# A decoder layer with experts on one core: larger runs for the expert loads, softmax sums spread by one product, the causal mask on halves, and new orders of work

**Trace summary.** The page is one execution under the profiler, slowest core; times in us unless marked ns, Lnnn a source line. Parts: engine busy times, 40 slices in busy tenths (PEclk is TensorE's granted clock), DMA queues, the critical chain, the costliest instruction groups (busy, mean ns, idle before and its releaser), DMA issues.

```text
span 2209.3 us, 33260 instructions
## 1 busy us (share of the span) xinstructions
PE 1914.6 (87%) x10336; PEld 1102.9 (50%) x10336; DVE 1190.2 (54%) x2817; ACT 983.6 (45%) x2353; POOL 449.0 (20%) x446
## 2 busy tenths in 40 slices
PE   4999999999999999999899989999999988735660
PEld 2355545564555545554555455635564545534540
DVE  4446662667366645665466636673667356313335
ACT  1546343653466255625463446444653456112223
POOL 2030033001400051005100320023001400154455
PEclk8699989999999999989999999999999999879995
DMA  8046012110212020202030112012120201059987
GB/s 218 1 155 189 25 50 77 38 40 22 86 40 58 1 106 33 53 14 103 26 61 15 65 62 53 25 40 87 33 46 13 94 15 44 15 174 222 216 200 247
DMA packets 83331, 169.18 MB, mean 77 GB/s; under 512 B 15504, under 2 KB 41360, under 8 KB 82512
## 3 DMA queue, kind: packets, MB, share of 16 engines
q1 hardware_dynamic: 58288, 101.50, 17.0%
q0 software_dynamic: 24864, 65.46, 9.7%
HBM read 82.33 MB, written 84.31 MB: 75 GB/s over the span
## 4 chain that ended last, share of the span: by engine, by line
PE 72%; DMA 9%; DVE 7%; issue 5%; ACT 4%; POOL 2%; SPq 0%; DVEq 0%; ACTq 0%; POOLq 0%
PE G L789 33%; DMA sum<-xT,idx_add 8%; PE T L931 7%; PE G L939 6%; PE S L921 6%; PE T L854 6%; PE S L830 4%; PE S L844 4%; ACT pT L482 2%; PE G L868 2%; PE S L916 1%; DVE negmax L1296 1%; PE G L862 1%; POOL slots L714 1%; DVE negmax L1171 1%
## 5 line engine op out<-in xcount | busy, mean ns | idle before, releaser
L1296 DVE TENSOR_REDUCE negmax<-S 128x1 f32<-128x512 f32 x512 | 324.5, 684 | 133.8 <-PE S L830 131.2
L1101 ACT ACTIVATE pT<-S 128x512 f32<-128x512 f32 x512 | 272.6, 604 | 230.6 <-PE S L844 229.0
L714 POOL DMA_INDIRECT slots<-x2s,rows x256 | 246.8, 964 | 361.6 <-DVE rows L1264 286.0
L1056 ACT ACTIVATE probs<-S,negmax 128x128 f32<-128x128 f32 (+3 forms) x512 | 265.9, 529 | 107.3 <-DVE negmax L1171 106.2
L1171 DVE TENSOR_REDUCE negmax<-S 128x2 f32<-128x256 f32 (+3 forms) x256 | 209.7, 819 | 89.6 <-PE S L921 89.4
L691 POOL TENSOR_SCALAR varps<-mv 128x4 f32<-128x4 f32 x16 | 3.6, 227 | 1194.3 <-DVE mv L1193 1194.3
L931 PE MATMUL T<-ident,probs 128*128 128x128 f32 x1280 | 191.9, 281 | 34.8 <-DVE probs L1180 16.0
L931 PEld LDWEIGHTS T<-ident,probs 128*128 128x128 f32 x1280 | 144.0, 142 | 123.8 <-issue 72.0
L482 ACT COPY pT<-T 128x512 f32<-128x512 f32 (+2 forms) x192 | 153.6, 800 | 113.1 <-PE T L931 112.3
L921 PE MATMUL S<-k2s,parts 64*128 64x128 f32 (+3 forms) x1536 | 187.5, 349 | 0.0
L1180 DVE TENSOR_SCALAR probs<-probs,rrow 128x128 f32<-128x128 f32 (+3 forms) x512 | 179.1, 392 | 9.1
(11 more groups left out here) (167 smaller groups left out, 2463.4 us busy)
## 6 DMA issues: line engine op xcount, KB each, us to landing
cross_w<-in_expert_w_dram SPq DMA_DIRECT2D x64, 384.0 KB, 4.3
slots<-zero POOLq DMA_DIRECT2D x8, 1284.0 KB, 29.5
v2s<-slots SPq DMA_DIRECT2D x64, 160.5 KB, 3.4
q_parts<-q1parts SPq DMA_DIRECT2D x32, 256.0 KB, 2.3
k1st<-k_parts SPq DMA_DIRECT2D x48, 128.0 KB, 4.4
q1st<-q_parts SPq DMA_DIRECT2D x96, 64.0 KB, 5.0
parts<-q_parts SPq DMA_DIRECT2D x96, 64.0 KB, 2.2
xT<-in_x_turned_dram SPq DMA_DIRECT2D x8, 512.0 KB, 4.3
```

The lines of the kernel that those rows point to most:

```text
L714: pool.indirect_dma_start(out=slots, out_offset=bass.IndirectOffsetOnAxis(ap=rows[:, t * TOPK + j:t * TOPK + j + 1], axis=0), in_=x2s[:, t ...
L1056: nc.scalar.activation(probs[:, n % 3, j, 0:w], s_slot(at, "S2", n)[:, j, 0:w], ACT.Exp, bias=negmax[:, n % 4, j:j + 1], accum_out=rowsum[ ...
L1101: nc.scalar.activation(p1[:, i // 2, 2 * (i % 2) + j, :], s_slot(at, "X", n)[:, j, :], ACT.Exp).then_inc(s_sem(at, "X", n, j), 1)
L1296: nc.vector.tensor_reduce(negmax1[:, g % 2, j, i % 2, i // 2:i // 2 + 1], s_slot(at, "M", n)[:, j, :], AX_X, ALU.max, negate=True).then_in ...
```

**Old kernel.**

- median of 3 runs: 2213.96 us (2205.66 to 2215.82)
- the profiled execution: 2211.02 us, span 2209.3 us
- TensorE busy (share of the span): 1914.6 us (87%)
- VectorE busy: 1190.2 us (54%)
- ScalarE busy: 983.6 us (45%)
- GpSimd busy: 449.0 us (20%)
- DMA: 169.18 MB, mean 77 GB/s

**Task.**

```python
def _L0_attn_ref(x, ...):                # 16 query heads of 16, 4 key/value heads
    ...
    attn = jax.nn.softmax(scores / SCALE, axis=-1)
    out = jnp.einsum('bghns,bhsd->bghnd', attn, v)
    ...
def _L0_xattn_ref(query_input, key_input, ...):   # 16 heads of 64
    ...
    scores = jnp.where(causal[None, None, :, :], scores, -jnp.inf)
    pattern = jax.nn.softmax(scores, axis=-1)
    ...
def _L0_ffn_ref(hidden_states, ...):     # TOP_K = 8 of E = 64, CAPACITY = 128
    shared = _silu(gu[:, :Is]) * gu[:, Is:] @ shared_down_w
    shared = shared * jax.nn.sigmoid(x @ shared_gate_w)
    probs = jax.nn.softmax(logits, axis=-1)
    w, idx = jax.lax.top_k(probs, TOP_K)
    w = w / jnp.sum(w, axis=-1, keepdims=True)
    ...
    buf = jnp.zeros((E, CAPACITY + 1, H), x.dtype).at[e_flat, slot].set(x[tok])
    gu_e = jnp.einsum('ech,ehf->ecf', buf, expert_gate_up_w)
    act = _silu(gu_e[..., :I]) * gu_e[..., I:]
    out_e = jnp.einsum('eci,eih->ech', act, expert_down_w)
    y = out_e[e_flat, slot] * w_flat[:, None]
    ...
x = _layernorm(x + _L0_attn_ref(x, ...))
x = _layernorm(x + _L0_xattn_ref(x, ctx_1024, ctx_1024, ...))
x = _layernorm(x + _L0_ffn_ref(x, ...))
```

**Change tried.**

- The rows of all experts lie token-slot by token-slot in DRAM (row = rank x 64 + expert), so that four experts load in one DMA with runs of 5 KB. Weights load in pairs, runs of 6 KB, with room for 16 experts; the weights 8 to 15 are loaded into `pT` once the last stage has read it. The ranks need fewer steps on VectorE.
- SM goes. RS is one product with a constant matrix that writes each head's sum to its 32 rows; VectorE takes 1/x of all 128x512 and multiplies.
- The mask, one product with 128 rows for each head, becomes two with 64 rows.
- In the first stage the keys come first, V2 stands earlier, and the large cross-attention weights are loaded between the maxima's stores. The loop's and the last stage's orders are new; in the last stage rank stands ahead of the shared part.
- In the tail GpSimd adds every second sequence, and VectorE takes over two small steps.

```diff
-EU = 8
+EU = 16
+XU = 8
+XG = 4
...
-HEAD = [("q1", 0), ("q1", 1), ("k1", 0), ("v1", 0)]
+HEAD = [("k1", 0), ("q1", 0), ("q1", 1), ("v1", 0)]
...
+    t = HEAD + [("V2", n) for n in range(4)]
+    t += self_attention_timeline(0, {AHEAD - 1: [("V2", n) for n in range(4, 8)]}, {})
+    return t + first_norm(engine, [("K2", 0), ("K2", 1)])
...
-            def load_weights(n, s):
-                sp.dma_start(we[:, s, :, :], e_w[bass.ds(n, 1)].rearrange("o p (c n) -> p (o c) n", c=DC + 1)).then_inc(we_in[s], 16)
+            def load_weights(pair, s):
+                sp.dma_start(pair_of_weights(s), e_w[bass.ds(pair, 1)].rearrange("o p n -> p (o n)")).then_inc(we_in[s // 2], 16)
 
             def load_tokens(n, s):
-                sp.dma_start(xg[:, s, :], slots[bass.ds(n * CAP, CAP), :]).then_inc(xg_in[s], 16)
+                sp.dma_start(xg[:, s:s + XG, :], slots[0:SLOTS, :].rearrange("(p e) n -> p e n", e=E)[:, bass.ds(n, XG), :]
+                             ).then_inc(xg_in[s // XG], 16)
...
+            load_weights(0, 0)
             g_written(sp, LAST, "K2", UNITS - 1)
             g_written(sp, LAST, "Q2", UNITS - 1)
-            for s in range(2, EU):
-                load_weights(s, s)
+            for s in range(2, 8, 2):
+                load_weights(s // 2, s)
+            g_written(sp, LAST, "PV2", UNITS - 1)
+            for s in range(8, EU, 2):
+                load_weights(s // 2, s)
...
-                elif kind == "SM":
+                elif kind == "RS":
+
                     pe.wait_ge(z_copied, at.after * KV1 + n + 1)
-                    dst = bank(at, "SM", n)
-                    for t in range(NT):
-                        i = nc.tensor.matmul(dst[:, 4 * t:4 * t + 4], zT[:, n, t * P:(t + 1) * P], sum_rows[:], start=True, stop=True)
-                    i.then_inc(g_ready, 1)
-                elif kind == "RS":
-
-                    dst = bank(at, "RS", n, ("SM", n))
-                    for t in range(NT):
-                        i = nc.tensor.matmul(dst[:, t * P:(t + 1) * P],
-                                             rwide[:, t * P:(t + 1) * P],
-                                             ident[:], start=True, stop=True)
-                    i.then_inc(g_ready, 1)
+                    nc.tensor.matmul(bank(at, "RS", n), sum_of_head[:], zT[:, n, :], start=True, stop=True).then_inc(g_ready, 1)
...
-                        nc.tensor.matmul(banks[j][:, qt * P:w], identb[:], maskb[:], start=True, stop=False,
+                        nc.tensor.matmul(banks[j][:, qt * P:w], identh[rows, 0, :], maskh[rows, 0, :], start=True, stop=False,
+                                         skip_group_check=True)
+                    for j in range(2):
+                        rows = slice(64 * j, 64 * j + HD2)
+                        nc.tensor.matmul(banks[j][:, qt * P + 64:w], identh[rows, 1, :], maskh[rows, 1, 64:P], start=False, stop=False,
                                          skip_group_check=True)
...
-                elif kind == "SM":
-                    g_written(v, at, "SM", n)
-                    nc.vector.reciprocal(rsum1[:], g_bank(at, "SM", n)[:, 0:4 * NT]).then_inc(rsum1_done, 1)
-                    v.wait_ge(rsum1_done, at.after * KV1 + n + 1)
-                    nc.vector.tensor_copy(rwide.rearrange("p (s o) -> p s o", o=32),
-                                          rsum1[:].rearrange("p (s o) -> p s o", o=1).to_broadcast([P, 4 * NT, 32])).then_inc(g_sem(at, "SM", n), 1)
                 elif kind == "RS":
                     g_written(v, at, "RS", n)
-                    nc.vector.tensor_tensor(zT[:, n, :], g_bank(at, "RS", n), zT[:, n, :], ALU.mult).then_inc(z_divided, 1)
-                    v.wait_ge(z_divided, at.after * KV1 + n + 1)
+                    if n >= 1:
+                        v.wait_ge(z_divided, at.after * KV1 + n)
+                    nc.vector.reciprocal(rwide, g_bank(at, "RS", n)).then_inc(rsum1_done, 1)
+                    v.wait_ge(rsum1_done, at.after * KV1 + n + 1)
                     v.sem_inc(g_sem(at, "RS", n), 1)
+                    nc.vector.tensor_tensor(zT[:, n, :], rwide, zT[:, n, :], ALU.mult).then_inc(z_divided, 1)
...
             for b in range(B):
-                v.wait_ge(f_in[b], 32)
-                nc.vector.tensor_tensor(fin[b], fin[b], fin1[b], ALU.add).then_inc(f_sum, 1)
-                v.wait_ge(f_sum, b + 1)
+                if b % 2 == 0:
+                    v.wait_ge(f_in[b], 32)
+                    nc.vector.tensor_tensor(fin[b], fin[b], fin1[b], ALU.add).then_inc(f_sum[0], 1)
+                v.wait_ge(f_sum[b % 2], b // 2 + 1)
```

More of the change, by code:

```diff
@@ L32 @@
 SLOTS = E * CAP
-DROPPED = 2 * SLOTS
+LAST_ROW = 200000
 EPS = 1e-5
@@ L69, in self_attention_timeline @@
         if i == 2 * NT - 1:
-            later += [(x + 3, ("E1", g)), (x + 5, ("SM", g)), (x + 7, ("RS", g))]
+            later += [(x + 3, ("E1", g)), (x + 5, ("RS", g))]
         order += beside_x.get(x, [])
     last = KV1 - 1
-    assert {event for _, event in later} == {("PV1", (last, NT - 1)), ("E1", last), ("SM", last), ("RS", last)}
-    return order + [("PV1", (last, NT - 1)), ("E1", last)] + beside_x.get("E1", []) + [("SM", last), ("RS", last)]
+    assert {event for _, event in later} == {("PV1", (last, NT - 1)), ("E1", last), ("RS", last)}
+    return order + [("PV1", (last, NT - 1)), ("E1", last)] + beside_x.get("E1", []) + [("RS", last)]
 def first_norm(engine, fill):
@@ L132 @@
[L132 to L136, removed]
@@ new lines @@
+    q1:0 T2:7 Q2:3 S2:9 S2:10 PV2:1 T2:9 S2:11 T2:10 q1:1 K2:4 S2:12 T2:11 S2:13 Q2:4 S2:14 S2:15 PV2:2 k1:0 S2:16
+    T2:13 T2:14 S2:17 K2:5 T2:15 Q2:5 S2:18 PV2:3 S2:19 T2:17 K2:6 S2:20 T2:18 S2:21 Q2:6 T2:19 S2:22 S2:23 PV2:4
+    T2:21 K2:7 T2:22 S2:24 T2:23 S2:25 Q2:7 S2:26 T2:25 S2:27 S2:28 T2:26 S2:29 T2:27 S2:30 T2:29 S2:31 T2:30 PV2:5
+    T2:31 PV2:6 PV2:7 NT:0 V2:0 X:0,0 x2T:0 V2:2 x2T:1 X:0,1 gate:0 X:0,2 X:0,3 NT:1 ug:0 X:0,4 X:0,5 X:0,6 ug:1
+    X:0,7 X:1,0 ug:2 X:1,1 X:1,2 X:1,3 X:1,4 X:1,5 E1:0 NT:2 X:1,6 X:1,7 ug:3 X:2,0 X:2,1 X:2,2 V2:4 X:2,3 E1:1
@@ new lines @@
+    R2:7 K2:3 R2:8 S2:9 q1:0 S2:10 T2:8 R2:9 Q2:3 S2:11 R2:10 R2:11 q1:1 S2:12 K2:4 S2:13 R2:12 R2:13 S2:14 Q2:4
+    S2:15 T2:12 R2:14 S2:16 R2:15 S2:17 k1:0 K2:5 R2:16 S2:18 R2:17 Q2:5 S2:19 T2:16 v1:0 R2:18 S2:20 R2:19 S2:21
+    R2:20 K2:6 R2:21 Q2:6 S2:22 S2:23 T2:20 R2:22 R2:23 K2:7 S2:24 S2:25 R2:24 Q2:7 T2:24 S2:26 R2:25 S2:27 R2:26
+    S2:28 R2:27 S2:29 S2:30 R2:28 R2:29 T2:28 S2:31 R2:30 M:0,0 R2:31 M:0,1 M:0,2 M:0,3 M:0,4 M:0,5 o2:0 M:0,6 M:0,7
+    o2:1 ln2:0 M:1,0 M:1,1 norm2:0 V2:1 M:1,2 M:1,3 M:1,4 M:1,5 M:1,6 M:1,7 gate:0 M:2,0 M:2,1 ug:0 uu:0 M:2,2 ug:1
@@ new lines @@
+    M:2,3 uu:1 M:2,4 rank:0 M:2,5 M:2,6 ug:2 M:2,7 V2:3 M:3,0 uu:2 M:3,1 M:3,2 M:3,3 ug:3 M:3,4 M:3,5 uu:3 M:3,6
+    RS:0 M:3,7 down:0 down:1 RS:1 RS:2 RS:3 o1:0 o1:1 ln1:0 K2:0 norm1:0 K2:1
+"""
+LAST_TENSOR = """
+    x1T:0 x1T:1 Q2:0 Q2:1 S2:0 S2:1 S2:2 S2:3 T2:0 K2:2 T2:1 S2:4 Q2:2 T2:2 S2:5 T2:3 S2:6 T2:4 PV2:0 S2:7 T2:5 K2:3
+    S2:8 T2:6 Q2:3 T2:7 S2:9 S2:10 PV2:1 T2:8 S2:11 S2:12 T2:9 K2:4 T2:10 S2:13 Q2:4 T2:11 S2:14 S2:15 T2:12 PV2:2
+    S2:16 T2:13 K2:5 S2:17 T2:14 Q2:5 T2:15 S2:18 S2:19 T2:16 PV2:3 T2:17 S2:20 K2:6 T2:18 S2:21 Q2:6 T2:19 S2:22
+    T2:20 PV2:4 S2:23 T2:21 K2:7 T2:22 S2:24 S2:25 T2:23 Q2:7 S2:26 T2:24 PV2:5 S2:27 T2:25 T2:26 S2:28 S2:29 T2:27
+    S2:30 T2:28 PV2:6 S2:31 T2:29 T2:30 T2:31 PV2:7 o2h:0 o2:0 o2h:1 o2:1 ln2:0 x2T:0 x2T:1 gate:0 rank:0 ug:0 ug:1
+    uu:0 uu:1 ug:2 ug:3 uu:2 uu:3 down:0 down:1
@@ new lines @@
+"""
+LAST_SCALAR = """
+    x1T:0 x1T:1 Q2:0 Q2:1 S2:0 S2:1 S2:2 K2:2 T2:1 S2:3 S2:4 T2:2 Q2:2 T2:3 S2:5 S2:6 T2:5 PV2:0 S2:7 T2:6 S2:8 K2:3
+    T2:7 S2:9 Q2:3 S2:10 PV2:1 T2:9 S2:11 S2:12 T2:10 K2:4 S2:13 T2:11 Q2:4 S2:14 S2:15 PV2:2 T2:13 S2:16 K2:5 T2:14
+    S2:17 Q2:5 T2:15 S2:18 PV2:3 T2:17 S2:19 K2:6 T2:18 S2:20 T2:19 S2:21 S2:22 Q2:6 T2:21 S2:23 T2:22 PV2:4 S2:24
+    K2:7 T2:23 Q2:7 S2:25 S2:26 T2:25 S2:27 T2:26 S2:28 T2:27 S2:29 PV2:5 S2:30 T2:29 S2:31 T2:30 PV2:6 T2:31 PV2:7
+    x2T:0 x2T:1 gate:0 ug:0 ug:1 ug:2 ug:3
@@ new lines @@
+"""
+LAST_VECTOR = """
+    Q2:0 S2:0 S2:1 R2:0 S2:2 Q2:1 R2:1 T2:0 S2:3 S2:4 R2:2 R2:3 R2:4 S2:5 K2:2 S2:6 T2:4 Q2:2 R2:5 S2:7 R2:6 S2:8
+    R2:7 K2:3 S2:9 R2:8 S2:10 R2:9 Q2:3 T2:8 S2:11 R2:10 S2:12 R2:11 S2:13 R2:12 K2:4 S2:14 S2:15 Q2:4 T2:12 R2:13
+    S2:16 R2:14 R2:15 R2:16 S2:17 K2:5 Q2:5 R2:17 S2:18 T2:16 S2:19 R2:18 S2:20 R2:19 K2:6 R2:20 S2:21 S2:22 T2:20
+    R2:21 Q2:6 S2:23 R2:22 R2:23 S2:24 R2:24 S2:25 K2:7 Q2:7 S2:26 T2:24 R2:25 S2:27 R2:26 R2:27 S2:28 S2:29 R2:28
+    S2:30 R2:29 T2:28 R2:30 S2:31 R2:31 o2:0 o2:1 ln2:0 norm2:0 gate:0 rank:0 ug:0 ug:1 uu:0 uu:1 ug:2 ug:3 uu:2
+    uu:3 down:0 down:1
@@ L161, in loop_stage, with events_of @@
+"""
+def events_of(table):
     events = []
-    for word in {"tensor": LOOP_TENSOR, "scalar": LOOP_SCALAR, "vector": LOOP_VECTOR}[engine].split():
+    for word in table.split():
         kind, number = word.split(":")
```

(114 more changed lines are left out.)

104 lines of the change are left out of this document (45 added, 59 removed).

**Predicted.** It took TensorE as the bound up to the experts and DMA in the expert loop; 54 - 16 + 12 + 8 + 5 + 3 + 27 = 93 us off 2214 gave 2121 us, between 2080 and 2165.

**Effect.** The edit saved 2.4% of the run time.

The kernel after the change takes 2158.5 us (median of 4 runs, 2156.4 to 2167.4) against 2210.3 us: a ratio of 0.976, 95% interval 0.973 to 0.979. The forecast was 2121 us in a range of 2080 to 2165, so the gain of 52 us is a little over half of the 93 forecast.

What follows compares the result with a forecast made beforehand.

Steps and rivals of the forecast that it cites:

- 54 us of TensorE off for the sums: Spreading the sums: two steps costing 70.2 us of TensorE go, 32 products at 0.50 us (16 us) come; 54 us removed.
- 3.8 us for a reciprocal of 512 columns: VectorE's reciprocals of 512 columns instead of 16: estimated at 3.8 us each, some 100 us more of VectorE in all.
- 16 us given back behind the last group of each stage: Long reciprocal standing in front of the output projection: about 2 us in each of eight stages, 16 us given back.
- the reciprocals hide beside TensorE inside a stage: Inside a stage, the some 100 us more of VectorE's reciprocals was to hide beside TensorE.
- 8 us for the mask: Mask on halves: lets two products run beside each other, worth about 8 us.
- bring the ranking forward (5 us): Last stage: ranking ahead of the shared expert starts the scatters 5 us earlier.
- 12 us off the first stage: First 60 us, TensorE busy for 31.9: value products and later weight loads fill or shorten some 12 us of gaps.
- 27 us off the experts: Expert loop: if DMA no longer bounds, 64 adds go at 2.4 instead of 3.1 us; 45 us at most, 27 counted.
- longer runs relieve the adds: Expert loop: runs growing from 3 and 1.3 KB to 6 and 5 KB might stop DMA bounding the adds; 27 us counted.
- 3 us off the tail: Tail, shared by two engines: gives 3 us.
- The prediction's contrary case, 2235 us: Reciprocals delay maxima and TensorE, 3 us for each of 32 groups; adds stay at 3.1 us: about 2235 us; slower: 0.04.

**Why the prediction was right in its direction and range, and wrong in its terms.**

The main cause of the measured gain is two parts of the change that work together in the loop of stages: the mask on halves, and the new orders of work (the tables that tell each engine what comes next). Without either, most or all of the gain is gone. With the mask on halves and the sums' single product put into the old orders, the kernel took 2226.5 us, slower than the 2210 before; with the whole change but for the mask, left whole, it took 2189.6 us at best, and in the profiled run, of 2217.3 us, its loop was as long as before (1633.7 against 1634.0 us). With both it took 2158.5. The loop makes 50.4 us of the difference that the orders make, with the same 8435 products in it: 27.8 us of idle time, and 22.6 us of products, at a granted clock of 0.98 instead of 0.97. The sums' single product, forecast as the largest gain, is not shown to gain anything: alone it cost 42 us, and no run left it out of the new orders. No run changed the orders alone either.

- Forecast 54 us of TensorE off for the sums, as one 128x512 product was taken to cost 0.50 us. Mis-sized: each such product leaves two records, and the 256 records from which that price was read are 128 products; so 32 of the new one cost 36.4 us instead of 16, and the two old steps' 70.2 us fell by 34.
- Forecast 3.8 us for a reciprocal of 512 columns: it took 3.36. Forecast 16 us given back behind the last group of each stage: it came to 26. TensorE's wait ahead of the output projection grew from 6.0 to 18.6 us, and 13.8 more stood behind VectorE before the shared part's last product:

```profile
L859 PE MATMUL G<-wo,zT 128*128 128x256 f32 x768 | 179.5, 392 | 25.4 <-DVE zT L1368 18.6 <-issue 4.3 <-ACT zT L1114 2.4
...
L859 PE MATMUL G<-sdownw,zT 128*128 128x256 f32 x256 | 59.0, 384 | 14.7 <-DVEq L1367 13.8 <-DVE zT L1406 0.9
```

- Put in alone with the old orders, the product and its reciprocals made the kernel 42 us slower (2253.1 us), with 32 us more of TensorE's idle time in the loop and a granted clock of 0.96 there instead of 0.98. That the reciprocals hide beside TensorE inside a stage, as the forecast had it, is the step that failed in these orders.
- Forecast 8 us for the mask. The mechanism was right and the size off: two half products side by side save about 0.16 us a step (1.12 to 0.96 us), so some 40 us in 256 steps by this estimate. The Trainium skill's "TensorE: Matmul & The Clock Gate", Part 3, says that products in different row groups run concurrently in one array; the trace agrees, with two half products of 0.227 us each that together take 0.23 us. What the prediction lacked is that the worth depends on what stands around: nothing alone in the old orders (2214.2 us), where the granted clock in the loop fell from 0.98 to 0.96 and took back what the steps saved (31 of 36 us in the loop, by estimate); 27 us in the old orders beside the sums' single product (2253.1 to 2226.5); at least 31 us in the new orders (2189.6 at best to 2158.5). Why the clock fell is not shown: TensorE's wait of 0.86 us ahead of the fall stands in the kernel before as well. The group rows mislead here: 74.7 us of mask before and 67.1 + 51.6 after look like a loss, because overlapping groups are each counted in full.
- The new orders stood in the prediction only where they shorten the first stage and bring the ranking forward (5 us). That their weight in the loop was not asked was its largest gap. In the last stage, too, the two products in the old orders left 203.0 of 203.7 us, and the new orders 188.1. That the loop and the last stage still came to 61 us off against a forecast of 51 (54 - 16 + 8 + 5) is luck: a term too large and one too small cancelled.
- Forecast 12 us off the first stage: it grew by 4.7. The gaps were filled (TensorE is busy for 46.1 of the first 60 us, against 31.9), but what the reciprocals cost there was left out: with the single product alone in the old orders the first stage took 148.2 us instead of 139.2, with the mask on halves as well 150.3. Against that the new first stage, 143.9, is 6.4 us shorter. The granted clock from 90 to 120 us, 0.95 before, is 0.67 both after the whole change and with the single product alone.
- Forecast 27 us off the experts: they grew by 8.5, and that 36 us is the largest part of the 49 by which the profiled run missed the forecast gain. The step that failed is that longer runs relieve the adds. They lowered the DMA engines' share from 0.89 to 0.73, but the loads now come in bursts of 642 and 768 KB; an add issued into one took up to 9.0 us to land, and TensorE waited for tokens for 63 us inside the loop over the experts (88.2 us in all, 25.4 of them ahead of the first). With tokens and weights loaded singly and 16 experts' weights still early the adds took 182.4 us and the kernel 2143.9; with the tokens alone put back to single loads 213.9 and 2172.3. So it is the weights' pairs that cost; the tokens' fours are not shown to. The Trainium skill's "DMA: Bandwidth & Descriptors", Queues, rings and completion order, says that each DMA engine takes turns between queues by whole packets of several descriptors. By that rule an add behind longer descriptors waits longer for its turn. The longest add fits this (9.0 us to land against 7.8 before), the median does not (4.3 against 5.4), and no run here separates the rule from the size of the load.
- Forecast 3 us off the tail: it grew by 3.7. GpSimd takes 2.3 to 2.8 us for the sum that VectorE does in 1.2, with its small powers between them, and twice a small step of VectorE, 0.17 us elsewhere, took 1.6 us beside GpSimd's sum.
- The prediction's contrary case, 2235 us, held in part: the adds stood 3.2 us apart, no closer than before, and the long reciprocals held TensorE up, if by 32 us in the loop and not by 3 for each of 32 groups. What kept it from coming true is the worth of the mask and of the orders, which the forecast had at 8 us and not at all.

**What to carry to other kernels.**

Judge a saving on one engine in the order of work in which it will run: the mask on halves was worth nothing alone in the old order, 27 us there beside another change, and 31 us at least in an order made anew; and read the granted clock of the stage beside the busy time, as it can take back what shorter products save. Where small latency-bound transfers share the DMA engines with bulk loads, count the gap between the small ones and not the engines' busy share, and try the bulk loads in smaller pieces: here 384 KB at a time in place of 768.

**What was not expected of the hardware.**

Shorter products gave a longer time for the products around them: with the mask on halves in the old orders the granted clock stood at 1.2 GHz for 12 us in a stage, and the same product took 3.68 us instead of 2.00. A busy share of the DMA engines that fell from 0.89 to 0.73 went with slower scatter-adds (200.9 us for 64 against 192.4).
